# Weight mixing in one block, three feed-forward outputs placed between first-layer products, and second-attention normalisations on GpSimd

## The chip, the core and the metric

The kernel runs on one core of one Trainium2 chip. The time is device microseconds (us) of one execution; the number to predict is the median of a few executions of the changed kernel, beside 212.8 us for the kernel before. The engines are TensorE (PE for its products, PEld for its weight loads), VectorE (DVE), ScalarE (ACT), GpSimd (POOL) and SyncE (SP). Each works through its own list of instructions in order, and they meet only at semaphores.

## What is computed

Two gated blocks, each an attention and a feed-forward network, over 8 batches of 128 rows of 128 numbers. Shortened from the reference:

```python
x = x + tanh(g_xattn[0]) * attention0(ctx, ctx, layernorm(x), mask)   # 16 heads of 8
x = x + tanh(g_ffn[0])   * ffn0(layernorm(x))
x = x + tanh(g_xattn[1]) * attention1(layernorm(x), ctx, ctx)         # one head, causal
x = x + tanh(g_ffn[1])   * ffn1(layernorm(x))                         # 16 experts, top 1, and a shared one

def ffn0(x):                       # E=8 weight sets mixed for each batch b, F=512
    g   = mean_s(relu(x @ gate_w1.T + gate_b1) @ gate_w2.T + gate_b2)
    mW1 = W1 + einsum('be,efh->bfh', g, TW1);  mb1 = b1 + g @ Tb1
    mW2 = W2 + einsum('be,ehf->bhf', g, TW2);  mb2 = b2 + g @ Tb2
    u   = gelu(x @ mW1[b].T + mb1[b])
    return u @ mW2[b].T + mb2[b]
```

layernorm is (x - mean) / sqrt(var + 1e-5) over the row.

## The kernel before, in words

Everything stays in on-chip memory from the loads to the sorting of rows for the experts. The order on each engine is written out by hand, one block of code per engine. The stages, with their place in the profiled span: loads and first attention to about 99 us; the mixing of ffn0's weights and its first layer; ffn0's second layer together with the second attention and the router's products, to about 152 us; shared expert, sorting and expert tiles to the end.

**Mixing and first layer.** mix(m), m from 0 to 15, is four products on PE (L1091) into one of the banks 3 to 6; VectorE adds the base weights (L781) and writes the result to mW1T (m below 8) or mW2T (m from 8 on). In the rows these two show under the names of the memory that they reuse, `keys` and `early`. The first-layer products of a batch ("hidden b", L1103) are four products into bank 0 or 1, ScalarE's four GELUs of the batch (L532) write uT, shown as `tw`, and hidden b waits until the GELUs of b-2 have emptied its bank. PE's order is mix 0 to 9, hidden 0, mix 10, hidden 1, mix 11, and so on to mix 15, hidden 6 and hidden 7. After the last GELU ScalarE loads another table of functions (L534).

**Second layer and second attention.** PE runs a loop over steps s. The second-layer output of batch s ("output s": four products, L1126, and the bias product, L1127) opens step s; then come, for batches that lag by fixed numbers of steps, the transposition of the softmax's numerators (lag 4, tile p1, shown as `c`), the transposition of the normalised rows xn (lag 2), the scores (lag 3, L1152 and the mask L1153), the transposition of the rows normalised for the router (lag 7), attention times values (lag 4, L1161), the queries (lag 2, L1165), and the router's product (lag 8, L1131). VectorE adds output s to x (L787), takes mean and variance (L654, L655), and so on; var3_ready and var4_ready tell that the variance before the second attention (third normalisation) and before the router (fourth) is there. For each, ScalarE makes 1/sqrt(var + eps) as exp(-0.5 ln(var + eps)) in two instructions (L453, L454, function inv_std), and VectorE then writes the normalised rows (L658, function normed). GpSimd has nothing to do between L406 and the sorting of rows (L414).

Of the kernel before, what the change touches and what calls it, by code (L numbers as in the profile page):

```python
# [13 lines left out]
P = 128  # L14
# [10 lines left out]
def flamingo_gated_blocks(nc, a, out):  # L25
# [25 lines left out]
    with ctx:  # L51
        def sb(name, shape, dt=F32):
            return ctx.enter_context(nc.sbuf_tensor(name, shape, dt))
# [41 lines left out]
        eps = sb("eps", [P, 1])  # L95
        empty_row = sb("empty_row", [P, RECORD])
# [83 lines left out]
        OUT_BANKS = (7, 2, 3, 6)  # L180
        SHARED = [(0, 0, 0, 1), (1, 0, 2, 3), (0, 1, 4, 5), (1, 1, 0, 1)]
# [13 lines left out]
            var3_ready rstd3_ready xn3_made xn3_T xn3_T_out q_ready q_out scores1 max1_made probs1 rden1_made probs1_T probs1_T_out  # L195
            attn1 x3_made var4_ready rstd4_ready xn4_made xn4_T xn4_T_out
# [111 lines left out]
        def _(pool):  # L308
            steps = [0]

            def step(i):

                steps[0] += 1
                i.then_inc(sem["pool_step"], 1)
                pool.wait_ge(sem["pool_step"], steps[0])

            pool.memset(eps[:], EPS).then_inc(sem["eps_made"], 1)
            step(pool.memset(ident[:], 0.0))
# [78 lines left out]
            for b in range(5, B):  # L397
# [9 lines left out]
                             ).then_inc(sem["g_rows_made"], 1)  # L407

# [33 lines left out]
        def _(act):  # L442
# [86 lines left out]
            for b in range(B):  # L529
                act.wait_ge(sem["hidden"], b + 1)  # L530
                for f in range(FC):
                    i = A(uT[:, b, f, :], bank[b % 2][:, f * P:(f + 1) * P], ACT.Gelu_apprx_tanh, bias=mb1[:, f, b:b + 1])  # L532
                i.then_inc(sem["gelu_made"], 1)
# [3 lines left out]
            for s in range(B + 6):  # L537
# [12 lines left out]
                if 5 <= s < B + 5:  # L550
                    b = s - 5
                    act.wait_ge(sem["var4_ready"], b + 1)
                    inv_std(3, slice(b, b + 1), "rstd4_ready")
# [10 lines left out]
                if s < B:  # L564
                    act.wait_ge(sem["var3_ready"], s + 1)
                    inv_std(2, slice(s, s + 1), "rstd3_ready")
                if 6 <= s:
                    b = s - 6
                    act.wait_ge(sem["xn4_T"], b + 1)
                    A(xnT[:, b, :], bank[7][:, 0:P], ACT.Copy).then_inc(sem["xn4_T_out"], 1)  # L570
# [74 lines left out]
        def _(v):  # L645
# [138 lines left out]
            for s in range(B + 6):  # L784
# [9 lines left out]
                if 6 <= s:  # L794
                    b = s - 6
                    v.wait_ge(sem["rstd4_ready"], b + 1)
                    normed(3, b, "xn4_made")
# [6 lines left out]
                if 1 <= s < B + 1:  # L804
                    b = s - 1
                    v.wait_ge(sem["rstd3_ready"], b + 1)
                    normed(2, b, "xn3_made")
# [138 lines left out]
        def _(pe):  # L946
# [6 lines left out]
            def col(i, n=1):  # L953
                return slice(i * P, (i + n) * P)
# [139 lines left out]
            for m in range(10):  # L1094
                mix(m)

            pe.wait_ge(*pre_emptied("w", 5))
            pe.wait_ge(sem["mixed_out"], 8)
            for b in range(B):
                if b >= 2:  # L1100
                    pe.wait_ge(sem["gelu_made"], b - 1)
                for f in range(FC):
                    n = mm(bank[b % 2][:, col(f)], mW1T[:, b, :, :].rearrange("p q r -> p (q r)")[:, col(f)],  # L1103
                           xnT[:, b, :], start=True, stop=True)
                n.then_inc(sem["hidden"], 1)
                if b < B - 2:
                    mix(10 + b)
            pe.wait_ge(sem["mixed_out"], 16)
            pe.wait_ge(sem["pad_made"], 1)
            pe.wait_ge(sem["vh_scaled"], 1)  # L1110
            pe.wait_ge(sem["g_rows_made"], 1)
# [6 lines left out]
            for s in range(B + 8):  # L1118
                if s < B:

                    pe.wait_ge(sem["gelu_made"], B - 1 + s if s < 2 else s + 1)
                    if s >= 2:
                        pe.wait_ge(sem["x2_made"], s - 1)
                    o = bank[s % 2][:, 0:P]
                    for f in range(FC):
                        mm(o, uT[:, s, f, :], mW2T[:, s, f, :, :].rearrange("p q r -> p (q r)"), start=(f == 0), stop=False)  # L1126
                    mm(o, g_rows[:, s, :], tb2[:], start=False, stop=True).then_inc(sem["ffn_out"], 1)  # L1127
                if 8 <= s:
                    b = s - 8
# [24 lines left out]
                if 7 <= s < B + 7:  # L1154
                    b = s - 7
                    pe.wait_ge(sem["xn4_made"], b + 1)
                    transpose(bank[7][:, 0:P], xn[:, b, :]).then_inc(sem["xn4_T"], 1)
# [13 lines left out]
                if s == B + 6:  # L1171
                    shared_part(WU, 0, 1)
# [132 lines left out]
```

## Time and profile before

| what | us |
|---|---|
| median of 3 runs | 212.8 (211.41 to 213.29) |
| profiled execution, first to last instruction | 209.3 |
| mixing and first layer, 101.07 to 122.50 | 21.43 |
| first three outputs, 122.50 to 128.60 | 6.10 |
| steps 3 to 7, an output in each, 128.60 to 141.60 | 13.00 |
| steps from 8 to the router's maximum, 141.60 to 152.60 | 11.00 |

The profiled execution has no time of its own beside its span; 212.8 less 209.3 leaves 3.5 us around the span. Busy shares over the whole span are TensorE 88%, VectorE 59%, ScalarE 55% and GpSimd 34%; they are averages over stages with different limits, so the stages are read one by one.

### The profile page before, as it was taken

What the parts mean: (1) busy time and instruction counts of PE and PEld (TensorE: products, weight loads), DVE (VectorE), ACT (ScalarE), POOL (GpSimd) and SP (SyncE); (2) the same over time, 40 slices, a digit from 0 to 9 for tenths busy, and PEclk for the clock granted to TensorE, in tenths of its full rate; (3) what the DMA queues carried; (4) which work ended last, traced back from release to release, by engine and by line L of the source; (5) the groups of instructions that cost most, each with busy time, mean ns of one, the idle gap of its engine ahead of it and who ended that gap; (6) DMA issues with size and microseconds to landing.
All of it is one profiled execution on the core that took longest, in us unless ns stands there. A gap on an engine that the chain in (4) does not pass through costs nothing.

```text
span 209.3 us, 4066 instructions
## 1 busy us (share of the span) xinstructions
PE 184.1 (88%) x1300; PEld 131.6 (63%) x1301; DVE 123.1 (59%) x349; ACT 114.4 (55%) x381; POOL 70.6 (34%) x76
## 2 busy tenths in 40 slices
PE   0488999999999999878999999999888987799980
PEld 0434555555556565547999986887545636799880
DVE  2439787676676758645674324689568402455650
ACT  2516666676757666664404683569674023576740
POOL 4097994937163400000700000000004730266663
PEclk9999999999999999999999999999999996999998
DMA  4969999999999999000000000000000229941000
GB/s 102 298 167 172 114 113 115 131 132 136 305 387 328 304 266 230 22 5 0 3 0 0 3 0 0 0 5 0 0 2 28 101 77 242 299 110 30 22 21 10
DMA packets 26165, 22.40 MB, mean 107 GB/s; under 512 B 2513, under 2 KB 21368, under 8 KB 26146
## 3 DMA queue, kind: packets, MB, share of 16 engines
q1 hardware_dynamic: 24402, 20.32, 47.5%
q0 software_dynamic: 928, 1.58, 2.4%
q10 hardware_dynamic: 816, 0.26, 0.5%
q8 instruction: 10, 0.16, 0.4%
q14 instruction: 9, 0.07, 0.2%
HBM read 17.29 MB, written 5.46 MB: 109 GB/s over the span
## 4 chain that ended last, share of the span: by engine, by line
PE 67%; DMA 10%; DVE 7%; issue 6%; POOL 4%; ACT 3%; SPq 1%; POOLq 1%; ACTq 0%; DVEq 0%
PE bank L1012 15%; PE bank L951 13%; PE bank L1091 7%; DMA keys<-sorted_rows 6%; PE bank L1052 5%; PE bank L1126 4%; PE bank L1013 3%; DMA c<-in_ctx 3%; PE bank L1244 3%; PE bank L1103 3%; POOL sorted_rows L414 2%; PE bank L1253 2%; PE bank L1063 2%; PE bank L1059 2%; PE bank L1127 2%
## 5 line engine op out<-in xcount | busy, mean ns | idle before, releaser
L498 ACT ACTIVATE probs<-bank,neg_max 128x128 f32<-128x128 f32 x128 | 36.6, 370 | 19.5 <-DVE neg_max L721 16.4
L1012 PE MATMUL bank<-keys,xnT 128*128 128x512 f32 x64 | 36.4, 653 | 0.8 <-DVE xnT L697 0.8
L721 DVE TENSOR_REDUCE neg_max<-bank 128x4 f32<-128x512 f32 x32 | 22.1, 690 | 19.9 <-PE bank L1013 19.9
L345 POOL TENSOR_TENSOR keys<-cT,head_of 128x2048 f32<-128x2048 f32 (+1 forms) x11 | 29.3, 2674 | 11.6 <-ACT cT L470 7.1
L414 POOL DMA_INDIRECT sorted_rows<-x_rows,slot_i x8 | 7.9, 992 | 58.3 <-DVE x_rows L850 56.5
L427 POOL DMA_INDIRECT out_x<-tw,token_of x17 | 16.8, 985 | 20.2 <-DVE tw L911 11.3
L727 DVE COPY probsT<-bank 128x512 f32<-128x512 f32 x32 | 21.8, 680 | 0.9 <-PE bank L951 0.9
L951 PEld LDWEIGHTS bank<-ident,probs 128*128 128x128 f32 x128 | 15.6, 141 | 8.2 <-ACT probs L498 4.3
L1244 PE MATMUL bank<-tw 128*128 128x128 f32 x136 | 19.2, 287 | 0.2 <-ACT tw L597 0.2
L951 PE MATMUL bank<-ident,probs 128*128 128x128 f32 x128 | 19.2, 273 | 0.0
L1244 PEld LDWEIGHTS bank<-tw 128*128 128x128 f32 x136 | 17.6, 202 | 0.6 <-ACT tw L597 0.5
L604 ACT ACTIVATE tw<-gate_up 128x512 f32 x17 | 10.6, 629 | 11.7 <-issue 7.6
L532 ACT ACTIVATE tw<-bank,mb 128x128 f32<-128x128 f32 x32 | 9.0, 372 | 11.9 <-PE bank L1103 11.9
L1091 PE MATMUL bank<-g_mix,tw 128*128 128x128 f32 x128 | 15.5, 275 | 0.0
L1091 PEld LDWEIGHTS bank<-g_mix,tw 128*128 128x128 f32 x128 | 14.8, 192 | 0.0
L1012 PEld LDWEIGHTS bank<-keys,xnT 128*128 128x128 f32 x64 | 10.6, 203 | 5.8 <-issue 4.9
L1052 PE MATMUL bank<-probsT,vals 128*32 128x128 f32 x256 | 13.6, 285 | 0.6 <-DVE probsT L727 0.6
L901 DVE TENSOR_TENSOR tw<-bank,tw 128x256 f32<-128x256 f32 x17 | 7.2, 424 | 11.3 <-PE bank L1244 7.0
L1253 PE MATMUL bank<-down,tw 128*128 x68 | 11.0, 284 | 2.2 <-DVE tw L911 2.0
L1013 PE MATMUL bank<-mask_b,ident_b 128*128 128x512 bf16 x32 | 12.6, 395 | 0.0
L951 PE MATMUL bank<-ident,c 128*128 128x128 f32 x16 | 4.5, 373 | 8.9 <-DMA c<-in_ctx 8.4
L402 POOL TENSOR_SCALAR vh<-vh,tgate 128x1024 f32<-128x1024 f32 x1 | 2.9, 2862 | 25.0 <-DVE vh L703 25.0
(172 smaller groups left out, 344.2 us busy)
## 6 DMA issues: line engine op xcount, KB each, us to landing
tw<-in_L_ffn_TW SPq DMA_DIRECT2D x16, 256.0 KB, 14.4
gate_up<-in_L_ffn_gate_up_proj SPq DMA_DIRECT2D x1, 4096.0 KB, 33.0
sorted_rows<-empty_row SPq DMA_DIRECT2D x1, 3212.5 KB, 28.2
early<-sorted_rows SPq DMA_DIRECT2D x1, 1290.0 KB, 7.9
keys<-sorted_rows SPq DMA_DIRECT2D x1, 1216.0 KB, 11.6
x<-in_x SPq DMA_DIRECT2D x2, 256.0 KB, 5.4
early<-in_mask_Bx1xSxS_ik SPq DMA_DIRECT2D x2, 256.0 KB, 6.5
early<-in_L_ffn_W SPq DMA_DIRECT2D x2, 256.0 KB
```

What stands on the lines that cost most here:

```text
L345: pool.tensor_tensor(keys[b % 2][:, h:h + n, :], cT[:, b:b + 1, :].to_broadcast([P, n, P]), head_of[:, h:h + n].unsqueeze(2).to_broadcast( ...
L427: pool.indirect_dma_start(out=out.rearrange("b s d -> (b s) d"), in_=y_out[k], in_offset=None, bounds_check=B * S - 1, oob_is_err=False, o ...
L498: i = A(probs[s % 3][:, h, :], bank[s % 3][:, h * P:(h + 1) * P], ACT.Exp, bias=neg_max[:, s, h:h + 1])
L721: v.tensor_reduce(neg_max[:, s, :], in_bank(s % 3), X, ALU.max, negate=True).then_inc(sem["max_made"], 1)
L727: v.tensor_copy(probsT[u % 2][:], in_bank(3 + u % 2)).then_inc(sem["probs_T_out"], 1)
L951: return pe.transpose(to, rows, ident[0:n, 0:n])
L1012: mm(bank[s % 3][:], xnT[:, b, :], keys[b % 2][:, HG * g:HG * g + HG, :], start=True, stop=False)
L1013: mm(bank[s % 3][:], ident_b[:], mask_b[:, b:b + 1, :].to_broadcast([P, HG, P]), start=False, stop=True).then_inc(sem["scores"], 1)
L1052: n = mm(bank[5 + b % 2][32 * h:32 * h + 32, col(g)], vals[b % 2][:, HG * g + h, :], probsT[u % 2][:, h, :], start=True, stop=True)
L1091: n = mm(bank[3 + m % 4][:, col(j)], w, g_mix[:], start=True, stop=True)
L1244: n = mm(bank[at + k % 2][:, col(f)], w_tile[k % 2][:, half + f, :], xs_T[k % 2], start=True, stop=True)
L1253: n = mm(bank[6 + k % 2][:, 0:P], act_T[k % 2][:, f, :], down[:, bass.ds(e, 1), f, :].rearrange("p a h -> p (a h)"), start=(f == 0), stop= ...
```

## The change

Three edits that belong together. (1) All 16 mixings come first, and the first-layer products only after VectorE has written the last of the mixed weights. (2) The first-layer products use banks 2 and 7 in place of 0 and 1, so that the outputs of batches 0, 1 and 2 (banks 0 and 1) can be issued between them: after hidden 2, 4 and 5. The step loop leaves these three out, and starts when all GELUs are done. (3) The third and fourth normalisations leave ScalarE and VectorE; GpSimd does them, in three instructions: add eps, raise to the power of -0.5, subtract and multiply. The lag of the router's transposition falls from 7 to 6 and of its product from 8 to 7, and the loop is one step shorter.

```diff
@@ GpSimd
+            step(pool.memset(minus_half[:], -0.5))
...
+            def normed(n, b, ready, done):
+                pool.wait_ge(sem[ready], b + 1)
+                step(pool.tensor_tensor(var_ln[:, b:b + 1], mv[:, n, b, 1:2], eps[:], ALU.add))
+                step(pool.tensor_tensor(rstd[:, n, b:b + 1], var_ln[:, b:b + 1], minus_half[:], ALU.pow))
+                pool.tensor_scalar(xn[:, b, :], x[:, b, :], mv[:, n, b, 0:1], rstd[:, n, b:b + 1],
+                                   ALU.subtract, ALU.mult).then_inc(sem[done], 1)
+            for s in range(B + 4):
+                if s < B:
+                    normed(2, s, "var3_ready", "xn3_made")
+                if s >= 4:
+                    normed(3, s - 4, "var4_ready", "xn4_made")
@@ ScalarE, step loop
-                    act.wait_ge(sem["var4_ready"], b + 1)
-                    inv_std(3, slice(b, b + 1), "rstd4_ready")
...
-                    act.wait_ge(sem["var3_ready"], s + 1)
-                    inv_std(2, slice(s, s + 1), "rstd3_ready")
@@ VectorE, step loop
-                    v.wait_ge(sem["rstd4_ready"], b + 1)
-                    normed(3, b, "xn4_made")
...
-                    v.wait_ge(sem["rstd3_ready"], b + 1)
-                    normed(2, b, "xn3_made")
@@ TensorE
+        HIDDEN_BANKS = (2, 7)
+        FFN_AFTER = {2: 0, 4: 1, 5: 2}
...
-            for m in range(10):
+            for m in range(16):
                 mix(m)
...
-            pe.wait_ge(sem["mixed_out"], 8)
+            pe.wait_ge(sem["mixed_out"], 16)
             for b in range(B):
...
                 n.then_inc(sem["hidden"], 1)
-                if b < B - 2:
-                    mix(10 + b)
+                if b in FFN_AFTER:
+                    ffn(FFN_AFTER[b])
+            pe.wait_ge(sem["gelu_made"], B)
...
-            for s in range(B + 8):
+            for s in range(B + 7):
+                if s < B and s not in FFN_AFTER.values():
+                    ffn(s)
```

**Place 1: TensorE around the end of the first layer.** Lines of the kernel before: L1091 is a mixing, L1103 a first-layer product, L1126 and L1127 an output. Before:

```order
L1091 MATMUL bank5<-g_mix,tw2 128x128 [waits mixed_out]
L1091 MATMUL bank5<-g_mix,tw2 128x128 x3
L1103 MATMUL bank1<-xnT,keys2 128x128 [waits gelu_made]
L1103 MATMUL bank1<-xnT,keys2 128x128 x3
...
L1103 MATMUL bank0<-xnT,keys2 128x128 [waits gelu_made]
L1103 MATMUL bank0<-xnT,keys2 128x128 x3
L1103 MATMUL bank1<-xnT,keys2 128x128 [waits gelu_made]
L1103 MATMUL bank1<-xnT,keys2 128x128 x3
L1126 MATMUL bank0<-early,tw1 128x128 [waits g_rows_made,vh_scaled,gelu_made,pad_made,mixed_out]
```

In the changed kernel L1094 is a mixing, L1120 a first-layer product, L1104 and L1105 an output, L954 a transposition, L1172 the queries. The last mixing and the first products, then the end of the first layer and the start of the step loop:

```order
L1094 MATMUL bank6<-g_mix,tw2 128x128 x3
L1120 MATMUL bank2<-xnT,keys2 128x128 [waits pad_made,vh_scaled,mb1_made,g_rows_made,mixed_out,pre_out_s]
...
L1104 MATMUL bank0<-early,tw1 128x128 [waits x2_made,gelu_made]
L1104 MATMUL bank0<-early,tw1 128x128 x3
L1105 MATMUL bank0<-tb2,g_rows 128x128
L1120 MATMUL bank2<-xnT,keys2 128x128 [waits gelu_made]
L1120 MATMUL bank2<-xnT,keys2 128x128 x3
L1120 MATMUL bank7<-xnT,keys2 128x128 [waits gelu_made]
L1120 MATMUL bank7<-xnT,keys2 128x128 x3
L954 MATMUL bank2<-ident,xn 128x128 [waits xn3_made,gelu_made]
L1172 MATMUL bank2<-xnT,w_t 128x128 [waits xn3_T_out]
L1104 MATMUL bank1<-early,tw1 128x128 [waits x2_made,gelu_made]
```

Behind hidden 7 there stood three outputs (the first of them is the last row of the rows before); now the transposition and the queries of batch 0 stand there, and output 3 behind them.

**Place 2: ScalarE after the last GELU.** Before (L532 a GELU, L453 and L454 inv_std, L563 the copy of transposed rows):

```order
L532 ACTIVATE tw1<-bank1,mb1 128x128 x3
L534 ACT_TABLE_LOAD
L453 ACTIVATE var_ln<-mv,eps 128x1 [waits var3_ready,bq_scaled]
L454 ACTIVATE rstd<-var_ln 128x1 [waits scalar_step]
L563 ACTIVATE xnT<-bank2 128x128 [waits xn3_T]
```

After (L550, L552, L577 the same three):

```order
L550 ACTIVATE tw1<-bank7,mb1 128x128 x3
L552 ACT_TABLE_LOAD
L577 ACTIVATE xnT<-bank2 128x128 [waits xn3_T,bq_scaled]
L566 ACTIVATE q1T0<-bank2,b_q 128x128 [waits q_ready]
L577 ACTIVATE xnT<-bank3 128x128 [waits xn3_T]
```

The copy that the queries of batch 0 wait for stands right behind the table load.

**Place 3: GpSimd between the bias rows and the sorting.** Before, two rows that follow each other:

```order
L406 COPY g_rows<-gT 8x1024 [waits consts_made,g_made]
L414 DMA sorted_rows<-x_rows,slot_i 3200x257 [waits rows_scaled,acc_made,rows_filled,slots_made]
```

After, the start and a piece of the middle:

```order
L410 COPY g_rows<-gT 8x1024 [waits consts_made,g_made]
L416 TENSOR_TENSOR var_ln<-mv,eps 128x1 [waits var3_ready]
L417 TENSOR_TENSOR rstd<-var_ln,minus_half 128x1 [waits pool_step]
L418 TENSOR_SCALAR xn<-x,mv,rstd 128x128 [waits pool_step]
...
L416 TENSOR_TENSOR var_ln<-mv,eps 128x1 [waits var4_ready]
L417 TENSOR_TENSOR rstd<-var_ln,minus_half 128x1 [waits pool_step]
L418 TENSOR_SCALAR xn<-x,mv,rstd 128x128 [waits pool_step]
```

There are 16 such groups of three, in the order third normalisation of batches 0 to 4, fourth of 0, third of 5, fourth of 1, third of 6, fourth of 2, third of 7, fourth of 3 to 7.

## Rows read from the trace of the kernel before

**Rows 1.** Stretches: length, busy (count) of the five engines, clock, DMA, GB/s.

```profile
101.07:122.50 21.43, 21.43 (x194) 21.43 (x192) 11.10 (x17) 9.22 (x29) 2.51 (x2) 1.00 0.01 2
128.60:141.60 13.00, 12.91 (x95) 10.79 (x94) 9.24 (x40) 7.63 (x38) 0.00 (x0) 1.00 0.01 2
141.60:152.60 11.00, 9.79 (x58) 7.16 (x57) 7.53 (x33) 8.23 (x40) 0.00 (x0) 1.00 0.00 0
```

**Rows 2.** Timeline, mixing and first layer: start, us, engine, line, operation, count, wait before.

```profile
101.07 9.01 PEld L1091 LDWEIGHTS bank<-g_mix,tw 128*128 128x128 f32 x80
110.00 0.97 PEld L1103 LDWEIGHTS bank<-xnT,keys 128*128 128x128 f32 x8
110.31 0.69 DVE L781 TENSOR_TENSOR early<-bank,w_t 128x512 f32<-128x512 f32 x1 [0.20 <-PE bank L1091]
111.26 1.14 ACT L532 ACTIVATE tw<-bank,mb 128x128 f32<-128x128 f32 x4 [8.12 <-PE bank L1103]
```

**Rows 3.** Timeline, the end of the first layer and output 0.

```profile
121.92 2.18 ACT L532 ACTIVATE tw<-bank,mb 128x128 f32<-128x128 f32 x8 [0.64 <-PE bank L1103]
123.18 0.97 PEld L1126 LDWEIGHTS bank<-early,tw 128*128 128x128 f32 x8 [0.59 <-issue]
124.11 1.28 ACT L534 ACT_TABLE_LOAD   x1
124.68 0.97 PEld L1126 LDWEIGHTS bank<-early,tw 128*128 128x128 f32 x8
```

**Rows 4.** Timeline, the end of step 2 and the start of output 3.

```profile
128.05 0.28 ACT L563 ACTIVATE xnT<-bank 128x128 f32<-128x128 f32 x1 [1.74 <-PE bank L951]
128.38 0.30 PEld L1165 LDWEIGHTS bank<-xnT,w_t 128*128 128x128 f32 x2 [0.56 <-ACT xnT L563]
128.60 0.97 PEld L1126 LDWEIGHTS bank<-early,tw 128*128 128x128 f32 x8
```

**Rows 5.** Timeline: outputs 5 and 6 around step 5; VectorE in step 4.

```profile
133.66 0.97 PEld L1126 LDWEIGHTS bank<-early,tw 128*128 128x128 f32 x8
133.81 0.35 DVE L802 SCALAR_TENSOR_TENSOR x<-bank,rden,x 128x128 f32<-128x128 f32 x1 [0.24 <-PE bank L1161]
...
136.30 0.97 PEld L1126 LDWEIGHTS bank<-early,tw 128*128 128x128 f32 x8
```

**Rows 6.** Timeline: numerators' transpositions in steps 8, 9 and 11, the router's in 9.

```profile
142.25 0.14 PEld L951 LDWEIGHTS bank<-ident,c 128*128 128x128 f32 x1
144.19 0.14 PEld L951 LDWEIGHTS bank<-ident,c 128*128 128x128 f32 x1
144.78 0.14 PEld L951 LDWEIGHTS bank<-ident,xn 128*128 128x128 f32 x1
147.86 0.14 PEld L951 LDWEIGHTS bank<-ident,c 128*128 128x128 f32 x1 [0.31 <-ACT c L541]
```

**Rows 7.** VectorE's groups, 121 to 153 us: busy us, mean ns, idle before.

```profile
L658 DVE TENSOR_SCALAR xn<-x,mv,rstd 128x128 f32<-128x128 f32 x16 | 5.4, 336 | 1.2 <-ACT rstd L454 1.2
L654 DVE BATCH_NORM_STATS2 stats<-x 128x6 f32<-128x128 f32 x16 | 4.5, 284 | 0.1
```

**Rows 8.** GpSimd's groups with 128x128 or 128x1 operands.

```profile
L358 POOL TENSOR_SCALAR w_t<-w_t,tgate 128x128 f32<-128x128 f32 x1 | 0.6, 612 | 0.0
L362 POOL TENSOR_SCALAR b_q<-b_q 128x1 f32<-128x1 f32 x1 | 0.2, 226 | 0.1
```

**Rows 9.** Timeline, the last batch's fourth normalisation.

```profile
149.86 0.18 DVE L655 BATCH_NORM_AGGREGATE mv<-stats 128x2 f32<-128x6 f32 x1
150.64 0.35 DVE L658 TENSOR_SCALAR xn<-x,mv,rstd 128x128 f32<-128x128 f32 x1 [0.37 <-ACT rstd L454]
```

**Rows 10.** Timeline, TensorE late in the span, after its idle stretch.

```profile
174.03 0.69 PE L951 MATMUL bank<-ident,xs_in 128*128 128x128 f32 x2 [2.27 <-DVE xs_in L894]
```

**Rows 11.** Stretches there, PE alone: length, busy, granted clock, DMA, GB/s.

```profile
174.00:174.50 0.50, 0.47 (x2) 0.50 0.94 263
...
177.50:178.00 0.50, 0.50 (x7) 1.00 1.13 320
```

More of the change, by code:

```diff
@@ L95, in flamingo_gated_blocks @@
         eps = sb("eps", [P, 1])
+        minus_half = sb("minus_half", [P, 1])
         empty_row = sb("empty_row", [P, RECORD])
@@ L531, in _ @@
                 for f in range(FC):
-                    i = A(uT[:, b, f, :], bank[b % 2][:, f * P:(f + 1) * P], ACT.Gelu_apprx_tanh, bias=mb1[:, f, b:b + 1])
+                    i = A(uT[:, b, f, :], bank[HIDDEN_BANKS[b % 2]][:, f * P:(f + 1) * P], ACT.Gelu_apprx_tanh, bias=mb1[:, f, b:b + 1])
                 i.then_inc(sem["gelu_made"], 1)
@@ L536, in _ @@
             act.wait_ge(sem["bq_scaled"], 1)
-            for s in range(B + 6):
+            for s in range(B + 5):
                 if 3 <= s < B + 3:
@@ L563, in _ @@
                     A(xnT[:, b, :], bank[2 + b % 2][:, 0:P], ACT.Copy).then_inc(sem["xn3_T_out"], 1)
[L564 to L568 removed]
+                if 5 <= s:
+                    b = s - 5
                     act.wait_ge(sem["xn4_T"], b + 1)
@@ L782, in _ @@
                                 ALU.add).then_inc(sem["mixed_out"], 1)
-            for s in range(B + 6):
+            for s in range(B + 4):
                 if s < B:
@@ L1092, in mix, with ffn @@
                 n.then_inc(sem["mixed"], 1)
-            for m in range(10):
+            def ffn(b):
+                pe.wait_ge(sem["gelu_made"], b + 1)
+                if b >= 2:
+                    pe.wait_ge(sem["x2_made"], b - 1)
+                o = bank[b % 2][:, 0:P]
+                for f in range(FC):
+                    mm(o, uT[:, b, f, :], mW2T[:, b, f, :, :].rearrange("p q r -> p (q r)"), start=(f == 0), stop=False)
+                mm(o, g_rows[:, b, :], tb2[:], start=False, stop=True).then_inc(sem["ffn_out"], 1)
+            for m in range(16):
                 mix(m)
             pe.wait_ge(*pre_emptied("w", 5))
-            pe.wait_ge(sem["mixed_out"], 8)
+            pe.wait_ge(sem["mixed_out"], 16)
+            pe.wait_ge(sem["mb1_made"], 1)
+            pe.wait_ge(sem["pad_made"], 1)
+            pe.wait_ge(sem["vh_scaled"], 1)
+            pe.wait_ge(sem["g_rows_made"], 1)
             for b in range(B):
@@ L1102, in _ @@
                 for f in range(FC):
-                    n = mm(bank[b % 2][:, col(f)], mW1T[:, b, :, :].rearrange("p q r -> p (q r)")[:, col(f)],
+                    n = mm(bank[HIDDEN_BANKS[b % 2]][:, col(f)], mW1T[:, b, :, :].rearrange("p q r -> p (q r)")[:, col(f)],
                            xnT[:, b, :], start=True, stop=True)
                 n.then_inc(sem["hidden"], 1)
-                if b < B - 2:
-                    mix(10 + b)
[L1108 to L1111, printed above, removed]
+                if b in FFN_AFTER:
+                    ffn(FFN_AFTER[b])
+            pe.wait_ge(sem["gelu_made"], B)
             def shared_part(w, h, at):
@@ L1115, in shared_part @@
                    ).then_inc(sem["shared_hidden"], 1)
-            for s in range(B + 8):
[L1119 to L1129, printed above, removed]
+            for s in range(B + 7):
+                if s < B and s not in FFN_AFTER.values():
+                    ffn(s)
+                if 7 <= s:
+                    b = s - 7
                     pe.wait_ge(sem["xn4_T_out"], b + 1)
@@ L1153, in _ @@
                     mm(o, ident_b[:], pad_b[:, b, :], start=False, stop=True).then_inc(sem["scores1"], 1)
-                if 7 <= s < B + 7:
-                    b = s - 7
+                if 6 <= s < B + 6:
+                    b = s - 6
                     pe.wait_ge(sem["xn4_made"], b + 1)
@@ L1170, in _ @@
                     shared_part(WG, 0, 0)
-                if s == B + 6:
+                if s == B + 5:
                     shared_part(WU, 0, 1)
```

10 lines of the change are left out of this document (2 added, 8 removed).

## The prediction

> **What bounds the kernel now.** I read the busy time by stretch first, since the shares of the whole span mix stages. From 101.07 to 122.50 us TensorE has no gap: 21.43 us busy in 21.43 us, while VectorE has 11.10 and ScalarE 9.22 us of work [rows 1]. In steps 3 to 7 it is busy for 12.91 of 13.00 us. Only after step 8 does it fall behind, 9.79 of 11.00 us. So in the region that the change touches, a microsecond counts when TensorE's own list waits; work taken off ScalarE, VectorE or GpSimd counts only where TensorE was waiting for it. Next I read the timeline for the cadences. Ten mixings take 110.00 - 101.07 = 8.93 us, 0.893 us each, and a first-layer group has as many weight loads, so the same [rows 2]. An output takes 124.68 - 123.18 = 1.50 us [rows 3]. A step with an output takes 136.30 - 133.66 = 2.64 us [rows 5]. What follows the router's maximum (routing, sorting, expert tiles) isn't touched, so I let it move as a whole.
>
> **Edit 1 and 2: the mixings first, three outputs between the first-layer products.** TensorE has the same products to do before output 3 as it had: 16 mixings, 8 first-layer groups, 3 outputs, a transposition and a query product. What changes is where it waits. I walk along its list to the start of output 3, which was at 128.60 us [rows 4].
>
> The last mixing's weights are in at 101.07 + 16 x 0.893 = 115.36. Hidden 0 now waits for VectorE to write mixing 15. For mixing 9 that write ended at 110.31 + 0.69 = 111.00, 1.00 us after its weights (110.00) [rows 2]; so hidden 0 starts at about 116.4, a new wait of 1.0 us. Before, hidden 0 stood behind ten mixings and needed eight, so nothing waited.
>
> The GELUs of a batch begin 111.26 - 110.00 = 1.26 us after the group's weights begin, and last 1.14 us [rows 2]. GELUs of batch 0 end at 116.4 + 1.26 + 1.14 = 118.8; hidden 1 is through at 118.2, and hidden 2, which needs that bank, starts at 118.9: 0.7 us of waiting. From there TensorE has six groups and three outputs, 6 x 0.89 + 3 x 1.50 = 9.9 us. I checked each GELU against it: hidden 3 comes 1.50 us later because of output 0, so the GELUs keep ahead of the bank waits. Hidden 7 starts at 127.9 and is through at 128.8.
>
> Then the step loop waits for the last GELUs. Those of batch 6 start at 127.0 + 1.26 = 128.2; eight in a row took 2.18 us [rows 3], so batch 7's are done at 130.4. The wait is 1.6 us. Behind them ScalarE loads its table, 1.28 us [rows 3], and only then copies the transposed rows of batch 0 (0.28 us), after which the query product and the start of output 3 took 128.60 - 128.33 = 0.27 us [rows 4]. Output 3 starts at 130.4 + 1.28 + 0.28 + 0.27 = 132.2. That is **3.6 us later** than 128.60. Before, the table load lay under outputs 0 and 1; that cover is what edit 2 takes away, and the outputs that it moves forward don't fill an idle engine, since mixings had filled it.
>
> **Steps 3 to 7** keep their 2.64 us: TensorE's list in them is the same, and it was busy for 12.91 of 13.00 us. Taking inv_std's two instructions off ScalarE and 0.34 us per normalisation off VectorE [rows 7] gives nothing there.
>
> **Steps 8 to 11** are where it can give. Transpositions of the numerators lie 1.94 us apart from step 8 to 9, and 147.86 - 144.19 = 3.67 us for the next two together [rows 6]. The last of these steps shows the dependence of a step on the one before (scores, maximum, exponent, transposition), some 1.76 us, which the change doesn't shorten. What ScalarE's lighter list can give is the excess of the other two over that, 0.2 each: **-0.4 us**.
>
> **Edit 3: the normalisations on GpSimd.** The trace shows no power on GpSimd, nor a subtraction and multiplication in one. Its rows are 0.226 us for a 128x1 and 0.612 us for a 128x128 operation with one scalar, and 0.1 us before an instruction that waits for the one before [rows 8]. One normalisation is then 0.23 + 0.1 + p + 0.1 + 0.61 = 1.04 + p us, with p the power. From below p is 0.23 (it is no cheaper than a multiplication of the same size); from above I take the 0.61 us of 128 times as many elements, since a power is many elementary operations. I take the middle, p = 0.4, so 1.44 us; a gain is excluded, as each is longer than the 0.34 us on VectorE. For the first three batches this is hidden: their outputs are ready from 121 us on, and TensorE asks for the rows after 130.
>
> From batch 4 on GpSimd has two a step: 2.88 us against a step of 2.64 us. So it falls behind. Third normalisations of batches 4 to 7 and fourth of 0 to 3 are eight in a row, and TensorE wants the last of them in step 9, by the router's transposition at 144.78 [rows 6] plus the shift. The first can start when batch 4's statistics are made, 0.28 us [rows 7] and 0.18 us [rows 9] after VectorE's update of step 4 at 133.81 + 0.35 = 134.16 [rows 5], at about 134.65 plus the shift. There are 144.78 - 134.65 = 10.1 us for them; they take 8 x 1.44 = 11.5 us. TensorE waits **1.4 us**, and the attention's product behind that transposition waits with it. Below 1.26 us per normalisation it would be nothing. After step 9 GpSimd has one per step and catches up.
>
> For the last batch the way from statistics to normalised rows was (150.64 + 0.35) - (149.86 + 0.18) = 0.95 us [rows 9], by ScalarE and VectorE; now it is 1.44 and a hand-over of about 0.1: 1.5, thus **+0.5 us**. The shorter lag saves nothing beside that, since the end of the loop hangs on this chain and not on the number of steps.
>
> The Trainium skill ("GPSIMD Engine Reference", Engine selection) holds that work with one input runs on GpSimd at roughly VectorE's rate. By it the normalising instruction would take VectorE's 0.34 us, a normalisation 1.17 us, and GpSimd would never be late: the sum would be 3.6 - 0.4 + 0.3 = 3.5 us. The rows speak against it, with 0.61 us on GpSimd for 128x128 [rows 8] beside 0.34 us on VectorE [rows 7].
>
> The constant minus_half is one memset more at the very start, where TensorE waits for loads; I cost it at nothing, 0.2 us if that cover were gone. The two removed semaphores cost nothing either way.
>
> **The sum:** 3.6 - 0.4 + 1.4 + 0.5 = 5.1 us on the profiled execution's 209.3 us. It has 3.5 us around it to the median of 212.8, which I keep: 217.9 us. With p = 0.23 a normalisation is 1.27 us, the lateness 0.1 and the tail 0.4: +3.7, 216.5 us. With p = 0.61 they are 3.1 and 0.8: +7.1, 219.9 us.
>
> **Rivals.** *The clock falls.* TensorE is idle for 1.6 us, does one transposition, and is idle for 1.4 us more. In this trace an idle stretch of 2.27 us (from 171.76 to 174.03) was followed by a granted clock of 0.50, the lower of the two levels, and by 177.50 it was 1.00 again [rows 10, 11]. Half the rate for some 3.3 us costs 1.6 us of work where TensorE has no slack: 219.5 us. For it: the two idle stretches make 3.0 us together. Against: each is shorter than that one. The Trainium skill ("TensorE: Matmul & The Clock Gate", HAM oscillation) states the same, that a wait between bursts lets the next burst start at the low clock; the rows here agree.
>
> *GpSimd becomes the bound outright.* If the power is a long piece of software, say p = 1.0, a normalisation is 2.04 us, eight are 6.2 us late, the tail costs 1.1 more than before: 3.6 - 0.4 + 6.2 + 1.1 = 10.5, 223.3 us. It decides from p = 0.6 on. Nothing in the trace bounds it surely.
>
> *The start costs less.* If ScalarE had its table before TensorE asks (the last GELUs 1.4 us earlier than I walk) and the power is cheap, 3.7 - 1.4 = 2.3 us less some tenths remain, about 214.7 us, within 1%. Against it: the last GELUs hang on hidden 7, and that on TensorE's full list.
>
> *Faster.* ScalarE's and VectorE's queues, not TensorE's list, set the pace of the steps. Then unloading them would bring steps 3 to 7 down by, say, 0.2 us each (1.0), the four steps after them from 1.85 to 1.4 us (1.8), and the loop is one step of 1.9 us shorter: -4.7 in place of -0.4 and the tail. With a cheap power and no waits at mixing 15 and hidden 2 (1.0 and 0.7) the time would be 212.8 + 3.6 - 1.7 - 4.7 = 210.0 us. It decides at 0.5 us a step. Against it stand TensorE's 12.91 of 13.00 us.
>
> **How the numbers follow.** Forecast, p between 0.23 and 0.61 and the clock kept: 0.46. Clock falls: 0.20. GpSimd the bound: 0.20. Start cheaper: 0.09. Faster: 0.05. The first three are slower by over 1% (0.86), the fourth is within 1% (0.09), the last faster (0.05); about 1%, or 2.1 us, is what the spread of the three runs lets one tell from no change. The time is the forecast's, 217.9. The range goes from the cheap power's 216.5 less 1.2 us for the scatter of the runs, 215.3, to the dear power with the clock's fall, 221.5, and half a microsecond: 222.0. That leaves out the quick cases and part of the GpSimd case.
>
> **What the profile after would show.** The first hidden group's weights at about 116.4, the last GELU's end at about 130.4, output 3 at about 132.2; steps 3 to 7 still 2.64 us; GpSimd without a gap from step 4 to step 9, and the router's transposition of batch 3 waiting for it. I would be wrong above all about the power's length, which counts some nine times, and wrong in sign if steps 3 to 7 came out shorter.

## The result, and the profile after

The changed kernel took 227.49 us (median of 4 runs, 225.59 to 228.69) beside 213.05 us for the kernel before (4 runs, 211.41 to 217.76): a ratio of 1.072, 95% interval 1.063 to 1.081, so 14.4 us slower. The forecast was 217.9 us with a range up to 222.0: the sign is right, the size far out. The profiled execution has a span of 223.8 us, against 209.3. Some executions of most kernels here, that of before included, take over 1.5% longer than its fastest one, and ratios do not count these.

Both kernels can be cut at the same five points of TensorE's list: the first mixing, the start of output 3, the start of output 5, the numerators' transposition of batch 4, and the router's maximum. The cuts lie at the first product of each group. The stretches after, as time, busy (count) of TensorE's products, its weight loads, VectorE, ScalarE and GpSimd, then granted clock, DMA share and GB/s:

```profile
102.97:134.38 31.41, 27.55 (x227) 26.10 (x226) 13.53 (x25) 12.12 (x36) 7.09 (x11) 0.99 0.00 1
134.38:141.92 7.54, 7.54 (x37) 6.33 (x37) 1.83 (x7) 1.97 (x8) 1.54 (x3) 0.61 0.00 0
141.92:150.81 8.89, 8.71 (x65) 7.31 (x64) 5.88 (x26) 4.37 (x20) 7.08 (x15) 1.00 0.01 2
150.81:167.32 16.51, 13.75 (x50) 9.40 (x51) 4.97 (x24) 5.03 (x21) 11.13 (x22) 0.60 0.00 0
```

The same cut of the kernel before:

```profile
101.15:128.71 27.56, 26.76 (x228) 25.68 (x227) 13.23 (x24) 13.22 (x40) 2.43 (x2) 1.00 0.01 1
128.71:133.77 5.06, 4.97 (x38) 4.05 (x36) 2.79 (x11) 2.54 (x13) 0.00 (x0) 1.00 0.00 0
133.77:142.26 8.49, 8.45 (x63) 7.01 (x61) 7.11 (x31) 5.64 (x29) 0.00 (x0) 1.00 0.01 3
142.26:152.61 10.35, 9.18 (x54) 6.79 (x54) 6.87 (x32) 7.57 (x36) 0.00 (x0) 1.00 0.00 0
```

With the 1.82 us by which the first mixing starts later, the four differences are 1.82 + 3.85 + 2.48 + 0.40 + 6.16 = 14.71 us at the router's maximum; behind it the rest is as long as before, within 0.2 us. Two of the four stretches ran at a clock of 0.61 and 0.60. The same products of the second stretch took 4.97 us before and 7.54 now, and the engine was busy for all of that: a busy engine is not a fast one. The page shows both falls in its row of granted clock by slice (40 slices of 5.6 us):

```profile
PEclk9999999999999999999999995997559999999998
```

Timeline after, the landmarks of the start: start, us, engine, line, operation, count, wait before.

```profile
118.26 1.86 PEld L1120 LDWEIGHTS bank<-xnT,keys 128*128 128x128 f32 x16 [0.99 <-issue]
...
132.17 1.28 ACT L552 ACT_TABLE_LOAD   x1
...
132.21 0.33 PE L954 MATMUL bank<-ident,xn 128*128 128x128 f32 x1 [1.37 <-ACT tw L550]
133.46 0.28 ACT L577 ACTIVATE xnT<-bank 128x128 f32<-128x128 f32 x1
...
133.79 0.80 PE L1172 MATMUL bank<-xnT,w_t 128*128 128x128 f32 x2 [1.26 <-ACT xnT L577]
```

Less 1.82 us, hidden 0 stands at 116.44 (forecast 116.4), the end of the last GELU at 130.35 (130.4), output 3 at 132.56 (132.2, which counted from the weight load of [rows 4], 0.11 us ahead of the first product). TensorE waits 1.37 us for the GELUs and 1.26 us for the copy behind the table load; these waits are new, [rows 3, 4] have a full list there.

TensorE's timeline later, outputs 3 to 5 and its waits for GpSimd's rows:

```profile
134.38 1.92 PE L1104 MATMUL bank<-early,tw 128*128 128x128 f32 x8
...
138.38 1.91 PE L1104 MATMUL bank<-early,tw 128*128 128x128 f32 x8
...
141.92 1.06 PE L1104 MATMUL bank<-early,tw 128*128 128x128 f32 x8
...
151.35 0.33 PE L954 MATMUL bank<-ident,xn 128*128 128x128 f32 x1 [0.24 <-POOL xn L418]
153.04 0.33 PE L954 MATMUL bank<-ident,xn 128*128 128x128 f32 x1 [1.07 <-POOL xn L418]
...
162.61 0.47 PE L954 MATMUL bank<-ident,xn 128*128 128x128 f32 x1 [0.41 <-POOL xn L418]
```

Outputs 3 and 4 take 1.92 us where output 5 takes 1.06; the transposition takes 0.33 us ahead of the second fall and 0.47 behind it. TensorE alone, by the microsecond (busy, clock, DMA share, GB/s):

```profile
133.00:134.00 1.00, 0.21 (x1) 0.75 0.00 0
134.00:135.00 1.00, 1.00 (x5) 0.50 0.00 0
...
141.00:142.00 1.00, 1.00 (x10) 1.00 0.00 0
...
152.00:153.00 1.00, 0.00 (x0) 1.00 0.00 0
...
154.00:155.00 1.00, 0.86 (x5) 0.50 0.00 0
```

The clock goes to the lower of its levels in the second of the two idle stretches and stays there for outputs 3 and 4, though TensorE has no gap in them. It goes there again behind the wait of 1.07 us and the idle time around it.

GpSimd's groups after, 120 to 168 us (busy us, mean ns, idle before):

```profile
L418 POOL TENSOR_SCALAR xn<-x,mv,rstd 128x128 f32<-128x128 f32 x16 | 12.7, 795 | 1.7
L417 POOL TENSOR_TENSOR rstd<-var_ln,minus_half 128x1 f32<-128x1 f32 x16 | 8.9, 557 | 1.3
L416 POOL TENSOR_TENSOR var_ln<-mv,eps 128x1 f32<-128x1 f32 x16 | 3.0, 188 | 32.0 <-DVE mv L666 32.0
```

And its timeline where it falls behind, the first and the last of nine normalisations in a row:

```profile
142.82 0.19 POOL L416 TENSOR_TENSOR var_ln<-mv,eps 128x1 f32<-128x1 f32 x1 [2.31 <-DVE mv L666]
143.08 0.56 POOL L417 TENSOR_TENSOR rstd<-var_ln,minus_half 128x1 f32<-128x1 f32 x1
143.75 0.79 POOL L418 TENSOR_SCALAR xn<-x,mv,rstd 128x128 f32<-128x128 f32 x1
...
157.26 0.79 POOL L418 TENSOR_SCALAR xn<-x,mv,rstd 128x128 f32<-128x128 f32 x1
```

Nine take 158.05 - 142.82 = 15.23 us without a gap, 1.69 us each; I had put 1.44.

### The profile page after: what moved, and what is told of

Its sections match the earlier page's. It is cut to its first block, busy times and chain, and to the rows that moved or that the text cites. A ratio compares the mean times of both kernels' runs of the same rounds, so it can differ in the third digit from the quotient of the medians.

```text
span 223.8 us, 4068 instructions
## 1 busy us (share of the span) xinstructions
PE 192.0 (86%) x1300; PEld 136.3 (61%) x1301; DVE 119.4 (53%) x333; ACT 109.0 (49%) x349; POOL 95.1 (42%) x125
## 4 chain that ended last, share of the span: by engine, by line
PE 64%; DMA 9%; POOL 8%; issue 7%; DVE 6%; ACT 2%; SPq 1%; POOLq 1%; ACTq 0%; DVEq 0%
PE bank L1015 14%; PE bank L954 12%; PE bank L1094 6%; DMA keys<-sorted_rows 5%; PE bank L1055 5%; PE bank L1128 3%; POOL xn L418 3%; PE bank L1016 3%; PE bank L1120 3%; PE bank L1251 3%; DMA c<-in_ctx 3%; PE bank L1104 3%; POOL rstd L417 2%; PE bank L1260 2%; PE bank L1066 2%
## 5 line engine op out<-in xcount | busy, mean ns | idle before, releaser
L1015 PE MATMUL bank<-keys,xnT 128*128 128x512 f32 x64 | 36.9, 660 | 0.8 <-DVE xnT L708 0.8
L954 PEld LDWEIGHTS bank<-ident,probs 128*128 128x128 f32 x128 | 15.6, 141 | 10.5 <-ACT probs L516 4.3
L954 PE MATMUL bank<-ident,probs 128*128 128x128 f32 x128 | 19.4, 273 | 2.0 <-issue 2.0
L1251 PE MATMUL bank<-tw 128*128 128x128 f32 x136 | 18.2, 276 | 0.2 <-ACT tw L608 0.2
L550 ACT ACTIVATE tw<-bank,mb 128x128 f32<-128x128 f32 x32 | 8.8, 378 | 18.4 <-PE bank L1120 18.4
L1251 PEld LDWEIGHTS bank<-tw 128*128 128x128 f32 x136 | 16.5, 192 | 0.5 <-ACT tw L608 0.4
L416 POOL TENSOR_TENSOR var_ln<-mv,eps 128x1 f32<-128x1 f32 x16 | 3.0, 188 | 32.0 <-DVE mv L666 32.0
L1094 PE MATMUL bank<-g_mix,tw 128*128 128x128 f32 x128 | 14.5, 275 | 0.0
L1094 PEld LDWEIGHTS bank<-g_mix,tw 128*128 128x128 f32 x128 | 14.4, 192 | 0.0
L954 PE MATMUL bank<-ident,xn 128*128 128x128 f32 x32 | 9.8, 342 | 4.5 <-POOL xn L418 2.4
L418 POOL TENSOR_SCALAR xn<-x,mv,rstd 128x128 f32<-128x128 f32 x16 | 12.7, 795 | 1.7
```

The costliest lines, as they stand in the source:

```text
L418: pool.tensor_scalar(xn[:, b, :], x[:, b, :], mv[:, n, b, 0:1], rstd[:, n, b:b + 1], ALU.subtract, ALU.mult).then_inc(sem[done], 1)
L954: return pe.transpose(to, rows, ident[0:n, 0:n])
L1015: mm(bank[s % 3][:], xnT[:, b, :], keys[b % 2][:, HG * g:HG * g + HG, :], start=True, stop=False)
L1094: n = mm(bank[3 + m % 4][:, col(j)], w, g_mix[:], start=True, stop=True)
L1251: n = mm(bank[at + k % 2][:, col(f)], w_tile[k % 2][:, half + f, :], xs_T[k % 2], start=True, stop=True)
```

## The experiments

After the result there were two theories. **A**: the three parts add up. The start costs what was forecast, GpSimd's instructions are dearer than costed, and either kind of wait pulls TensorE's clock down, which costs about 4 us of its own. **B**, the rival: the low clock accompanies the waits and doesn't carry the time; where only one part of the change is left it need not fall, and holding it up wins little. Each expectation gives the numbers of both.

**1. GpSimd's normalisations alone.** The order and the banks of before, with the normalisations and the shorter lags of after.

```diff
-        HIDDEN_BANKS = (2, 7)
-        FFN_AFTER = {2: 0, 4: 1, 5: 2}
+        HIDDEN_BANKS = (0, 1)
+        FFN_AFTER = {}
-            for m in range(16):
+            for m in range(10):
                 mix(m)
...
+                if b < B - 2:
+                    mix(10 + b)
...
```

> The order and the banks of the kernel before, and only the normalisations on GpSimd with the shorter lags. In the profile after one normalisation takes 1.69 us. Theory A (GpSimd comes late, the start of the step loop costs its queue, and the two kinds of wait let TensorE's clock fall, which costs again): no wait at the start and so no fall of the clock there; lateness 8 x 1.69 - 10.1 = 3.4 us, tail +0.8, unloading -0.4, so 216.6 us if the clock stays, and 3 to 4 us more, about 220, if it falls behind the waits on GpSimd; A expects the fall. Theory B (GpSimd's length alone holds everything behind step 8, and the clock only follows, since TensorE waits there anyway): 216.6 us, with or without the fall.

The four runs took 218.59, 223.33, 223.67 and 224.55 us beside 213.06 before. Only the first counts, so there is no ratio; the profile is that of the last. Two of its stretches, the start, and from the numerators of batch 4 to the router's maximum:

```profile
106.78:134.40 27.62, 26.76 (x228) 25.69 (x227) 13.55 (x25) 12.35 (x36) 5.06 (x8) 1.00 0.00 1
148.36:164.85 16.49, 13.79 (x50) 9.56 (x51) 4.97 (x23) 5.11 (x21) 11.12 (x22) 0.59 0.00 0
```

The start costs nothing (27.62 us, before 27.56), and the last stretch is as long as in after, at a clock of 0.59. So the second fall comes with GpSimd's waits alone, as A has it. The run that counts had a mean clock of 0.966, between 0.984 and 0.990 in those of before; its time lies between 216.6 and about 220 us, A's two figures.

**2. The order alone.** Mixings, banks and outputs as after; normalisations on ScalarE and VectorE, and the lags, as before (the GpSimd and lag lines of the change are undone).

> The order and the banks of the changed kernel, with the normalisations on ScalarE and VectorE and the lags of before. Theory A: 3.6 us for the waits at the start, and 2.5 us for the steps behind them at the low clock (in the profile after, steps 3 and 4 took 7.5 us in place of 5.1): 212.8 + 6.1 = 218.9 us, and a second fall of the clock does not come. Theory B, in which the clock costs nothing: 216.4 us.

222.56 us (221.61 to 225.88, the last of them profiled), ratio 1.043 (1.039 to 1.047): slower than either theory allowed. Both had missed a wait, which its timeline shows:

```profile
133.90 1.28 ACT L536 ACT_TABLE_LOAD   x1
135.20 0.29 ACT L455 ACTIVATE var_ln<-mv,eps 128x1 f32<-128x1 f32 x1
...
136.25 0.45 PE L953 MATMUL bank<-ident,xn 128*128 128x128 f32 x1 [3.69 <-DVE xn L660]
```

The inverse root of batch 0 stands on ScalarE behind all GELUs and the table load, so TensorE is idle for 3.69 us before its first transposition; the start takes 32.95 us and the next two outputs 8.54 us at a clock of 0.50. In kernel 5 below, which makes that root on GpSimd, the wait is 1.37 us: edit 3, for the first three batches, is what makes edit 2 bearable.

**3. Idle time filled.** The kernel after, with spare bf16 products into banks that are free, ahead of the wait for the GELUs, of the queries of batch 0, and of the waits for the rows normalised for the router of batches 3 to 6. They add work that nothing reads.

```diff
+            def filler(n, at):
+                for _ in range(n):
+                    mm(bank[at][:], ident_b[:], mask_b[:, 0:4, :], start=True, stop=True)
...
+            filler(6, 5)
             pe.wait_ge(sem["gelu_made"], B)
...
+                    if 3 <= b <= 6:
+                        pe.wait_ge(sem["x2_made"], B - 1)
+                        filler(4, 0)
                     pe.wait_ge(sem["xn4_made"], b + 1)
```

> The changed kernel with extra products whose result nobody reads, in the places where TensorE waits: six before it waits for the last GELUs, five before the queries of batch 0, four before each of the router's transpositions of batches 3 to 6. All waits stay. Theory A: the clock stays at 1.00 and the time falls by what it cost, 2.5 us at the start and 3 to 4 later: 221 to 222 us. Theory B: the waits on GpSimd are as long as before and end at the same time, so the part behind step 8 keeps its length; at most the 2.5 us of the start come back: 225 us or more.

222.76 us over four runs (three of them 221.5 to 223.8, the fourth 227.62), ratio 1.044 (1.038 to 1.050), some 5 us less than the kernel after with more work in it: A. Outputs 3 and 4 are back at 5.06 us and a clock of 1.00. Between 151 and 153 us the clock was still 0.50, as the wait for batch 2's rows had no filler.

**4. That wait filled too** (`2 <= b <= 6` in place of 3).

> As the run with extra products, and four more of them before the router's transposition of batch 2, where TensorE first waited about 1.1 us for GpSimd and after which the clock fell there for some 3 us. Theory A (lateness and clock add up): with the clock kept, the stretch from the numerators' transposition of batch 4 to the router's maximum falls from 15.4 to about 14.2 us, that is 10.4 of before, 3.4 of lateness and 0.8 of tail, less 0.4; the time falls by 1.2 to about 220.5 us. Theory B (GpSimd's length alone): the stretch stays at 15.4 us and the time at 221.7.

Of four runs two count, 220.34 and 220.96 us (the others 225.97 and 226.18), too few for a ratio. Two stretches, outputs 3 and 4, and from the numerators of batch 4 to the router's maximum:

```profile
133.57:138.64 5.07, 4.98 (x38) 4.07 (x37) 1.83 (x7) 1.97 (x8) 1.54 (x3) 1.00 0.00 0
147.56:162.56 15.00, 13.24 (x70) 8.16 (x71) 5.03 (x24) 4.99 (x21) 11.18 (x22) 1.00 0.00 1
```

This is the changed kernel at full clock, with the fillers' own work in it. The last stretch takes 15.00 us, in place of 16.51 after (1.51 less) and 10.35 before (4.65 more). Read as it stands, that is nearer to B's 15.4 than to A's 14.2. But the fillers hold TensorE back themselves, before the router's transposition of batch 4 (154.88, 155.74):

```profile
154.88 1.03 PE L1109 MATMUL bank<-mask_b,ident_b 128*128 128x512 bf16 x4
155.74 0.27 PE L954 MATMUL bank<-ident,xn 128*128 128x128 f32 x1
```

GpSimd had these rows ready before the filler began, and its last normalisation waits for VectorE's statistics, which hang on TensorE's products behind two fillers:

```profile
154.04 0.80 POOL L418 TENSOR_SCALAR xn<-x,mv,rstd 128x128 f32<-128x128 f32 x1
...
159.42 0.19 POOL L416 TENSOR_TENSOR var_ln<-mv,eps 128x1 f32<-128x1 f32 x1 [0.33 <-DVE mv L666]
```

Without the fillers of batches 4 and 5 those statistics would be there earlier: the last normalisation but one could start at 156.60, when GpSimd is free, in place of 157.36, and the last right behind it, at about 158.4 in place of 159.42. The stretch would then take about 14.0 us. This is an estimate from the trace, not a run. By it GpSimd's part is about 3.6 us and the clock's 2.5, and A's 14.2 us is met; the two times lie nearer to A's 220.5 than to B's 221.7 as well. So GpSimd's part lies between 3.6 and 4.65 us and the clock's between 1.5 and 2.5.

**5. Work shared out.** The order of after; GpSimd makes only the inverse root (two instructions), VectorE normalises, lags as before.

```diff
                 step(pool.tensor_tensor(var_ln[:, b:b + 1], mv[:, n, b, 1:2], eps[:], ALU.add))
-                step(pool.tensor_tensor(rstd[:, n, b:b + 1], var_ln[:, b:b + 1], minus_half[:], ALU.pow))
-                pool.tensor_scalar(xn[:, b, :], x[:, b, :], mv[:, n, b, 0:1], rstd[:, n, b:b + 1],
-                                   ALU.subtract, ALU.mult).then_inc(sem[done], 1)
+                pool.tensor_tensor(rstd[:, n, b:b + 1], var_ln[:, b:b + 1], minus_half[:], ALU.pow).then_inc(sem[done], 1)
```

> The order and banks of the changed kernel; GpSimd makes only the addition of eps and the power, VectorE writes the normalised rows, at the places and lags of before. A step then asks GpSimd for two times 0.19 + 0.27 + 0.56, about 1.0 us each, 2.0 us of 2.64. Both theories: GpSimd is never late. Theory A: the start's cost of e2 stays, 3.6 and 2.5 us, less at most 0.4 for ScalarE's lighter list: 218.5 to 219 us. Theory B: 216 to 216.5 us.

216.31 us (215.54, 215.82, 216.80, and one of 219.90), ratio 1.014 (1.010 to 1.018). The start, and from the numerators of batch 4 to the router's maximum:

```profile
102.34:133.48 31.14, 27.28 (x227) 25.83 (x226) 13.87 (x27) 12.12 (x36) 4.68 (x8) 1.00 0.00 1
147.03:157.23 10.20, 9.09 (x53) 6.76 (x54) 6.68 (x31) 5.08 (x22) 4.53 (x12) 1.00 0.00 1
```

GpSimd's lateness is gone altogether (10.20 us, before 10.35), and with it the second fall. The start costs 3.58 us still. The time is B's, for TensorE had the same two idle stretches there as in after, 1.37 and 1.26 us, and the clock stayed at 1.00 in the profiled execution; the three runs that count had a mean clock of 0.984 or 0.985. So A's clause that this pair of waits pulls the clock down does not hold for every kernel.

**6. The wait for mixing 15 taken away.** Kernel 5, with hidden 0 waiting for 8 mixings, and only the first output for all 16.

```diff
-            pe.wait_ge(sem["mixed_out"], 16)
+            pe.wait_ge(sem["mixed_out"], 8)
...
                 if b in FFN_AFTER:
+                    pe.wait_ge(sem["mixed_out"], 16)
                     ffn(FFN_AFTER[b])
```

> As the run with the power on GpSimd and the normalised rows by VectorE, but the first-layer products wait only for the eight mixings that they read, and the first output for all 16. Theory A: the 1.0 us before hidden 0 goes and nothing takes its place, since TensorE's list is full from hidden 2 on: 215.8 - 1.0 = 214.8 us. Rival: the GELUs hold the end, and the wait for the last ones grows by as much: 215.8 us.

TensorE alone (busy, clock, DMA share, GB/s), the start and the stretch at the low clock:

```profile
104.82:134.91 30.09, 27.05 (x228) 1.00 0.00 1
...
138.00:149.00 11.00, 11.00 (x49) 0.50 0.00 0
```

The start takes 30.09 us in place of 31.14, so that wait is worth its 1.0 us. But the time came out above both forecasts: 218.51, 218.72 and 219.78 us in the three of six runs that count, with a mean clock of 0.968 to 0.970 (kernel 5: 0.984 to 0.985); ratio to before 1.034 (1.024 to 1.043). In the profiled execution, one of the other three (222.86 us), the clock fell in output 3 and stayed at 0.50 from 138 to 149 us. One microsecond less of waiting, and more than that lost at a lower clock.

**7. Only the banks.** The order of before, with the first layer in banks 2 and 7, so that output 0 waits for the GELUs of batch 0 and not for all; the queries' transposition now waits for all GELUs.

```diff
+        HIDDEN_BANKS = (2, 7)
-                    pe.wait_ge(sem["gelu_made"], B - 1 + s if s < 2 else s + 1)
+                    pe.wait_ge(sem["gelu_made"], s + 1)
...
                     b = s - 2
+                    pe.wait_ge(sem["gelu_made"], B)
```

> The kernel before with one edit: the first-layer products use banks 2 and 7 in place of 0 and 1, so that output 0 need not wait until the GELUs of batch 6 have emptied its bank, and output s waits for the GELUs of batch s alone. The mixings stay between the first-layer products. Theory A (TensorE's list is the bound, so only its waits can be won): the 0.7 us that it waited before output 0 go, the table load stays under the outputs, the clock stays: 212.4 us. Rival: the wait returns one place later, at the transposition of batch 0, which needs bank 2 free and the normalised rows behind the table load: 213.0 us.

The start:

```profile
104.57:131.47 26.90, 26.53 (x228) 25.62 (x227) 13.33 (x24) 13.21 (x40) 2.44 (x2) 1.00 0.00 1
```

From the first mixing to the router's maximum 50.80 us, before 51.46: 0.66 us less, all of it at the start (26.90 us in place of 27.56), where A had 0.7. In time, ratio 0.996 (0.991 to 1.001): not told apart from before, and the lowest ratio of the kernels tried.

**8. The same with the roots on GpSimd** as in kernel 5: ScalarE's list is lighter, with no start cost and no lateness.

> The kernel before with hidden products in banks 2 and 7, and the two roots of a step on GpSimd (addition of eps and power, 1.0 us each), the normalised rows by VectorE. Theory A: 0.7 us from the banks, 0.3 us from ScalarE's lighter list in steps 8 to 10 (seen in the run with the power on GpSimd: 5.3 us from the transposition of batch 4 to that of batch 7 in place of 5.6), 0.5 us lost at the tail: 212.5 us. Rival (ScalarE's list sets the pace, as the prediction's fast case had it): 211 us or less.

50.89 us to the router's maximum, against 50.80 without; ratio to before 1.006 (1.000 to 1.012), its runs that count 211.70 to 213.63 us. That is about A's 212.5 and not the rival's 211 or less: unloading ScalarE gives nothing in the sum, with what the tail loses in it.

**9. The price of the instructions.** The kernel before, with spare instructions on GpSimd in its idle time, three of each, on a spare tile (`scr`); nothing is left out.

> The kernel before with three rounds of five GpSimd instructions that write to a spare tile, in the time when GpSimd has nothing to do (from 103.6 us on): the addition and the power on 128x1, the power on 128x8, a 128x128 instruction with one operation, and one with two (subtract, multiply, two scalars). Nothing waits for them: the time stays that of before. The changed kernel's two excesses over my estimates were 0.56 for the power in place of 0.40 and 0.80 for the normalised rows in place of 0.61. If both are the instructions' own price, they come out at 0.56 and 0.80 here too, and the one-operation form at 0.61; if the 0.80 is made by VectorE and TensorE working beside it in the step loop, the two-operation form is about 0.61 here. The power on 128x8 tells whether its price lies in the elements: about 0.6 if it does not, several times as much if it does.

GpSimd's groups, in the order: power of 8 columns, two-operation and one-operation normalising, power of 1 column, addition:

```profile
L418 POOL TENSOR_TENSOR scr<-scr,ones 128x8 f32<-128x8 f32 x3 | 5.0, 1653 | 0.2
...
L420 POOL TENSOR_SCALAR scr<-scr,eps,minus_half 128x128 f32<-128x128 f32 x3 | 2.4, 800 | 0.3
L419 POOL TENSOR_SCALAR scr<-scr,minus_half 128x128 f32<-128x128 f32 x3 | 1.8, 616 | 0.3
L417 POOL TENSOR_TENSOR scr<-scr,minus_half 128x1 f32<-128x1 f32 x3 | 1.7, 580 | 0.2
...
L416 POOL TENSOR_TENSOR scr<-scr,eps 128x1 f32<-128x1 f32 x3 | 0.6, 191 | 0.3
```

The same prices as in after (795, 557, 188 ns), in another stage and with VectorE's writing of the mixed weights beside some of the rounds and hardly any beside the last: they are the instructions' own and are not made by the step loop. One run of this kernel took 214.65 us, one of before on the same chip 215.50. The second operation costs 0.18 us. Seven more columns of the power cost 1.07 us, 0.15 each, beside 0.58 for the first.

## Why the prediction came out as it did

**Sign and mechanism right.** TensorE's waits at the start and GpSimd's lateness behind step 4 are where the time went, and steps at full clock keep their length: outputs 3 and 4 take 5.06 us before and 5.06 to 5.07 in kernels 1, 3, 4, 5, 7 and 8.

**The start** (+3.6 forecast): 3.85 us in after, 3.58 in kernel 5, where the clock stayed up; the other 0.27 us is the clock already low in the queries. The walk along TensorE's list met each landmark within 0.1 us up to the last GELU.

**Unloading ScalarE and VectorE** (-0.4): between output 5 and the router's maximum kernel 5, which unloads ScalarE alone, gains 0.16 us; kernel 8 nothing beyond kernel 7. Steps 3 and 4 are no shorter in kernels 1, 3 and 4, where VectorE is unloaded too. The faster rival is refuted.

**The step that failed first: "p = 0.4, so 1.44 us".** The power took 0.56 us and the normalising instruction 0.80, where I had priced two operations by a row of one, 0.61 us [rows 8]. A normalisation is 1.69 us, and since it counts nine times, 8 x 1.69 - 10.1 gives 3.4 us in place of 1.4, and the tail 0.8 in place of 0.5: 4.2 in place of 1.9. With the -0.4 that makes 3.8 us where 1.5 were forecast. Measured at full clock (kernel 4) are 0.43 us between output 5 and the numerators of batch 4 and 4.65 us behind, 5.1 together, or about 4.1 without what the fillers hold up by the estimate there. So even my dear bound, 3.1 + 0.8 - 0.4 = 3.5, was too cheap, as it let p vary and kept 0.61. One thing was not tested: with the shorter lag TensorE wants the router's rows of batch 3 in step 9 in place of step 10, and no run has GpSimd's normalisations with the old lags, so part of the lateness may be the lag's. The Trainium skill ("GPSIMD Engine Reference", Engine selection) says that work with one input runs at roughly line rate on GpSimd; 0.616 us with one operation and 0.80 with two, against 336 ns on VectorE [rows 7], speak against it.

**The step that failed second: the clock as a rival with 0.20, and 1.6 us.** It fell twice: 2.48 us at outputs 3 and 4, since it stayed low for some 6.5 us after the waits were over and not for 3.3, and 1.5 to 2.5 us behind GpSimd's waits (kernel 4), a fall that I had not considered. Together 4.0 to 5.0 us. Beyond its size the form was wrong: the falling clock and the late GpSimd were set up as alternatives with a chance each, and only the upper end of the range added the two, with 1.6 us; but the lateness itself makes TensorE wait, so they come together. The Trainium skill ("TensorE: Matmul & The Clock Gate", HAM oscillation) describes work at the low clock after a wait between bursts, there a longer wait, for DMA. The two falls here follow waits too, of 1.37 and 1.26 us and of 1.07 us; kernel 5, whose clock stayed up behind the same idle stretches, shows that it doesn't happen each time.

**The rest, 1.8 us before the first mixing,** lies outside the change. The profiled execution has one stop of TensorE in the first attention that that of before lacks:

```profile
45.22 0.38 PE L954 MATMUL bank<-ident,probs 128*128 128x128 f32 x2 [1.96 <-issue]
```

The trace names no releaser. The profiled executions of kernels 2 to 9 have such a stop at the same place too, of 1.1 to 2.0 us, and reach the first mixing 1.2 to 3.7 us later than that of before. Kernels 2 and 7 have no edited instruction ahead of the mixings, so the change doesn't make it. That other runs of before have the stop as well is likely, and not shown; what sets it off stays open. The 3.5 us that the forecast put around the span were misread in the same way: span and time differ by about 1.8 us in every run on record, and the rest is that the profiled execution of before was a quicker one than its median. The forecast's difference of 5.1 us doesn't hang on that.

So 5.1 us were forecast and 3.85 + 2.48 + 0.40 + 6.16 = 12.9 came within the changed part. Of the 7.8 us between them 0.2 to 0.3 lie at the start, 2.6 to 3.6 are GpSimd's lateness from output 5 on, and 5.0 to 4.0 are the clock's two falls. The first figures go with the estimate for kernel 4, the second with its trace as it stands.

## What to carry to other kernels

Before work is moved to an idle engine, price exactly the instructions that will run there (the same operation count and shape), and multiply by how many of them stand in a row ahead of the engine that waits: with eight in a row and one more at the end, 0.25 us too little became 2.3 us by the prediction's own sum. A new wait of TensorE can have a second price in its clock, 2.5 us here at outputs 3 and 4 and nothing in kernel 5, which comes on top of the wait and of any other cause, so it belongs into the range as a sum and not as an alternative. Where TensorE's list is full, putting one part of it ahead of another gains nothing by itself; look at what had been lying under the moved part, here a table load and an inverse root.

## What was not expected of the hardware

**The same idle stretches, another clock.** Idle for 1.37 and 1.26 us around one transposition, TensorE ran on at 0.50 in after and at 1.00 in kernel 5. In kernel 6, with 1.38 and 1.26 us, the clock fell a few products later. What decides it was not found.

**VectorE beside GpSimd.** In kernel 1's profiled execution two instructions of the first attention fall together that pass each other in the kernel before.

```profile
18.10 4.39 DVE L669 TENSOR_SCALAR xn<-x,mv,rstd 128x128 f32<-128x128 f32 x4
...
18.29 3.61 POOL L349 TENSOR_TENSOR keys<-cT,head_of 128x2048 f32<-128x2048 f32 x1
```

Those of the kernel before:

```profile
18.26 1.10 DVE L658 TENSOR_SCALAR xn<-x,mv,rstd 128x128 f32<-128x128 f32 x4
...
19.75 3.61 POOL L345 TENSOR_TENSOR keys<-cT,head_of 128x2048 f32<-128x2048 f32 x1 [1.26 <-PE bank L1013]
```

VectorE's four normalisations take 4.39 us beside GpSimd's multiplication and 1.10 us ahead of it, while GpSimd keeps its 3.61 us. TensorE is idle for 6.24 us behind that, and the first mixing starts at 106.78 us in place of 101.15. No other profiled execution here shows it: VectorE's four take 1.10 us in each. The Trainium skill ("GPSIMD Engine Reference", Specifications) says that the two engines share their way to the on-chip memory; the rows agree, and in this execution VectorE is the one that pays.
